# Fillers of one whole item per odd attention step, with tanh behind that step's exponentials

**Trace summary.** How to read it: one execution, slowest core, us unless ns; L and a number is a source line. 1 busy time by engine, 2 the same in 40 slices (tenths; PEclk the granted TensorE clock), 3 DMA queues, 4 the chain that set the end, 5 groups by cost and what they waited for, 6 DMA issues and landing times. The chain is left out here.

```text
span 2779.7 us, 47000 instructions
## 1 busy us (share of the span) xinstructions
PE 2633.4 (95%) x17294; PEld 943.7 (34%) x17294; DVE 1291.1 (46%) x2812; ACT 2132.9 (77%) x2370; POOL 543.2 (20%) x542
## 2 busy tenths in 40 slices
PE   6889999999999999999999999999999999999996
PEld 2223332333324333342333323333243333424233
DVE  3324445454444544445444454544445444454536
ACT  2877777777787777777877787777777777787881
POOL 2101122121222112121121221112121121221113
PEclk9999999999999999999999999999999999999998
DMA  4111021210202102121120202102021020211101
GB/s 150 47 45 61 24 82 31 58 59 20 92 21 77 47 21 85 32 74 39 35 79 24 85 29 74 50 13 92 27 79 39 21 92 24 78 36 54 26 9 38
DMA packets 81742, 144.08 MB, mean 52 GB/s; under 512 B 27584, under 2 KB 29504, under 8 KB 79424
## 3 DMA queue, kind: packets, MB, share of 16 engines
q1 hardware_dynamic: 79968, 139.81, 16.4%
q10 hardware_dynamic: 1504, 0.66, 0.1%
HBM read 88.48 MB, written 50.33 MB: 50 GB/s over the span
## 5 line engine op out<-in xcount | busy, mean ns | idle before, releaser
L567 ACT ACTIVATE probs<-psum 128x1024 f32<-128x1024 f32 x2048 | 1991.3, 1026 | 548.0 <-PE psum L978 547.2
L978 PE MATMUL psum<-probs,v 128*32 128x512 f32 x8192 | 987.5, 600 | 0.8 <-ACT probs L567 0.8
L978 PE MATMUL psum<-kstack,qstack 51*128 51x512 f16 x4096 | 673.5, 383 | 87.2 <-ACT probs L567 74.8
L978 PEld LDWEIGHTS psum<-kstack,qstack 51*128 51x128 f16 x4096 | 144.9, 93 | 825.9 <-ACT probs L567 483.5
L978 PEld LDWEIGHTS psum<-probs,v 128*32 128x32 f32 x8192 | 214.1, 109 | 512.5 <-issue 510.8
L478 POOL TENSOR_TENSOR ffn<-h,ffn 128x512 f16<-128x512 f32 x192 | 222.1, 1159 | 732.7 <-DVE ffn L737 631.4
L818 DVE STREAM_TRANSPOSE flipped<-psum 128x512 f32<-128x512 f32 x128 | 91.7, 716 | 364.8 <-PE psum L978 364.8
L692 DVE SCALAR_TENSOR_TENSOR tanh_out<-tanh_out,psum 128x512 f32<-128x512 f32 x192 | 130.5, 680 | 245.4 <-ACT tanh_out L548 245.4
L457 POOL TENSOR_TENSOR squares<-parts 128x512 bf16<-128x512 f16 x128 | 134.0, 1052 | 484.7 <-DVE parts L683 484.7
L978 PE MATMUL psum<-ffn,gateT 128*128 128x512 f16 x768 | 209.4, 382 | 8.5 <-DVE tanh_out L692 8.2
L683 DVE SCALAR_TENSOR_TENSOR parts<-psum,scales,parts 128x512 f16<-128x512 f32 x128 | 94.3, 736 | 253.8 <-ACT parts L539 253.7
(11 more groups left out here) (102 smaller groups left out, 1454.9 us busy)
## 6 DMA issues: line engine op xcount, KB each, us to landing
parts_dram<-parts SPq DMA_DIRECT2D x64, 512.0 KB, 2.8
qstack<-parts_dram SPq DMA_DIRECT2D x384, 64.0 KB, 2.1
kstack<-parts_dram SPq DMA_DIRECT2D x384, 64.0 KB, 2.1
x_pre<-in_x_t SPq DMA_DIRECT2D x17, 1024.0 KB, 5.0
x_res<-in_L_attn_x SPq DMA_DIRECT2D x16, 1024.0 KB, 5.2
out<-x_res SPq DMA_DIRECT2D x32, 512.0 KB, 2.7
kstack<-shift_parts SPq DMA_DIRECT2D x384, 4.0 KB, 1.7
ffn<-in_L_ffn_w_gate SPq DMA_DIRECT2D x1, 768.0 KB, 9.4
```

The lines of the kernel that those rows point to most:

```text
L567: nc.scalar.activation(probs[:, (STEPS * b + k) % SLOTS, 2 * pr:2 * pr + 2, :], scores[pr], ACT.Exp, scale=score_scale[par]).then_inc(prob ...
L978: return nc.tensor.matmul(o, lhsT, rhs, start=start, stop=stop)
```

**Starting point.**

| | before |
|---|---|
| time, median of 3 runs | 2783.86 us (2782.54 to 2784.75) |
| the profiled execution, its own time | 2781.8 us |
| its span in the profile | 2779.7 us |
| granted TensorE clock, mean | 0.994 |
| TensorE busy (matmul) | 2633.4 us, 95% |
| ScalarE busy | 2132.9 us, 77% |
| VectorE busy | 1291.1 us, 46% |
| GpSimd busy | 543.2 us, 20% |

**Task.**

```python
q = _split_heads(x @ Wq.T + bq)
k = _split_heads(x @ Wk.T + bk)
v = _split_heads(x @ Wv.T + bv)
scores = jnp.einsum('hbnd,hbmd->hbnm', k, q) * SCALE
attn = jax.nn.softmax(scores, axis=-1)
out = jnp.moveaxis(jnp.einsum('hbnm,hbmd->hbnd', attn, v), 0, 2).reshape(x.shape)
x = _layernorm(x + out @ Wo.T + bo)
gate, up = x @ wg.T, x @ wu.T
x = _layernorm(x + (jax.nn.silu(gate) * up) @ wd.T)
```

**Change tried.**

`FULL` is now a list of 32 blocks, one for each odd step, each of whole items: one qk or one out item, an x1T item with a qk item, a gate item with its up item (with a norm item ahead in two of them), one v or one down item. The last batch has such a list too (`POST_BLOCKS`: an empty first block, down items in halves); the first batch keeps the even layout, made by the new function `evenly`. For each item the plan notes whether it ends within 1250 ns of its step's fillers (`soon`): a gate item does, a qk item does not. ScalarE's operation is put after the second exponential of the same odd step if so, and after the second exponential of the next, even step if not; before, it came after the first exponential of the next step. The order keys of VectorE's and GpSimd's drains follow. No operation is added or removed.

```diff
-FULL = (some("qk", 0, 1, 2, 3) + some("out", 0, 1, 2, 3) + some("qk", 4, 5)
-        + some("x1T", 0, 1) + some("qk", 6) + some("x1T", 2, 3) + some("qk", 7) + gate_up(0, 1, 2)
-        + some("norm", 0) + gate_up(3, 4) + some("norm", 1) + gate_up(5, 6, 7, 8, 9, 10, 11)
-        + some("v", 0, 1, 2, 3) + some("down", 0, 1, 2, 3))
+FULL_BLOCKS = ([some("qk", j) for j in range(4)] + [some("out", j) for j in range(4)]
+               + [some("x1T", j) + some("qk", 4 + j) for j in range(4)]
+               + [some("norm", *{3: (0,), 5: (1,)}.get(g, ())) + gate_up(g) for g in range(2 * HCHUNKS)]
+               + [some("v", 0), some("v", 1), some("down", 0), some("v", 2), some("v", 3),
+                  some("down", 1), some("down", 2), some("down", 3)])
+FULL = [item for block in FULL_BLOCKS for item in block]
+
+
+def halves(kind, j):
+    half = COST[kind][0] // 2
+    return [[(kind, j, 0, half)], [(kind, j, half, 2 * half)]]
+
+
+POST_BLOCKS = ([[]] + [some("out", j) for j in range(4)] + [some("x1T", j) for j in range(4)]
+               + [gate_up(g) for g in range(2 * HCHUNKS)]
+               + [half for j in range(4) for half in halves("down", j)])
...
+def evenly(items, steps):
+
+    total = sum(COST[kind][0] * COST[kind][1] for kind, _ in items)
+    blocks = [[] for _ in range(steps // 2)]
+    at = 0
+    for kind, j in items:
+        count, cost = COST[kind]
+        where = [min(steps // 2 - 1, (at + cost * i + cost // 2) * (steps // 2) // total) for i in range(count)]
+        at += count * cost
+        for m in sorted(set(where)):
+            blocks[m].append((kind, j, where.index(m), count - where[::-1].index(m)))
+    return blocks
+
+
+SOON = 1250
...
+    def __init__(self, blocks, prepares):
+        self.items, self.pieces = [], [[] for _ in range(STEPS)]
+        self.starts, self.ends, self.soon = [], [], []
+        for m, block in enumerate(blocks):
+            took = 0
+            for kind, j, *part in block:
+                lo, hi = part or (0, COST[kind][0])
+                took += (hi - lo) * COST[kind][1]
+                if lo == 0:
+                    self.items.append((kind, j))
+                    self.starts.append(2 * m + 1)
+                    self.ends.append(0)
+                    self.soon.append(False)
+                n = len(self.items) - 1
+                self.ends[n], self.soon[n] = 2 * m + 1, took <= SOON
+                self.pieces[2 * m + 1].append((n, lo, hi))
+        items = self.items
...
-            at = max(at, self.ends[n] + (1.6 if kind in ("qk", "gate") else 1.0))
+            late = 0.5 if self.soon[n] else 1.5
+            at = max(at, self.ends[n] + {"qk": late + 0.55, "gate": late + 0.6, "up": 1.45}.get(kind, 1.0))
             dve.append((at, kind, j, n))
...
             if kind in ("qk", "gate"):
-                act.append((self.ends[n] + 1.0, kind, j, n))
+                act.append((self.ends[n] + late, kind, j, n))
...
-FULL_PLAN, PRE_PLAN, POST_PLAN = Plan(FULL, PREPARES), Plan(ONLY_PRE, PREPARES, PRE_STEPS), Plan(ONLY_POST, PREPARES[:-1])
+FULL_PLAN, PRE_PLAN, POST_PLAN = Plan(FULL_BLOCKS, PREPARES), Plan(evenly(ONLY_PRE, PRE_STEPS), PREPARES), Plan(POST_BLOCKS, PREPARES[:-1])
```

More of the change, by code:

```diff
@@ L106 @@
 PRE_STEPS = 52
-class Plan:
[L111 to L125, removed]
+def evenly(items, steps):
[10 more added lines that the diff above has]
+SOON = 1250
+class Plan:
+    def __init__(self, blocks, prepares):
[15 more added lines that the diff above has]
+        items = self.items
         self.unstarted = {p: sum(s < p for s in self.starts) for p in prepares}
@@ L1167, in everything @@
                             BATCHES - 1, w_parts)
-            first_plan = Plan(FIRST, [])
+            first_plan = Plan([[item] for item in FIRST], [])
             pe.wait_ge(weights_loaded, 32)
```

**Forecast.** The prediction took TensorE to bound the steady batches, its avoidable waits being scores waiting for their bank behind late exponentials. It summed 2784 - 110 + 5 = 2679 us, range 2655 to 2715.

**After the run.** The edit saved 2.3% of the run time.

The changed kernel took 2718.49 us (median of 4, 2717.21 to 2719.12) where the kernel before took 2783.2 us: ratio 0.9766, 95% interval 0.9749 to 0.9783. That is 64.7 us faster, and 3.5 us outside the predicted range on the slow side.

What follows compares the result with a forecast made beforehand.

Steps and rivals of the forecast that it cites:

- 110 us: TensorE's score waits at casts and tanh: 105 us over 14 full batches, about 5 us more in the first and last.
- the extra for paired tanh and for the first and last batch: Score waits: an estimated 0.8 us a full batch where two tanh sat together; about 5 us in first and last batch.
- 105 us: Score waits over 14 full batches: 8 casts at 0.39 us, 12 tanh at 0.30 us, plus 0.8 us each batch.
- the 0.05 us that the prediction allowed for: ScalarE: a 0.595 us tanh in an idle gap of about 0.54 us delays the next exponential some 0.05 us.
- The way to the other side: Tanh waits for its gate product or delays exponentials, casts gain nothing: 50 us more, 2834 us; chance of slower 0.03.
- 5 us for uneven steps ... and for ring waits: New layout: 5 us given back; a whole down item leaves ScalarE idle, at no cost to TensorE.

**Why the prediction was half right.**

**Main cause.** The gain comes from the place of ScalarE's casts and tanh behind a step's second exponential; what took about half of it back is one normalisation on VectorE that the new order of the fillers put ahead of a transpose that TensorE needs. In parts: the placement alone, with the layout of the kernel before, gave 2668.07 us where the kernel before took 2782.61 us: 114.5 us won. Whole items, with the v items ahead of the down items, gave 2658.22 us: 9.9 us more. The first down item, laid ahead of two v items, then cost 60.3 us: 2718.49 against 2658.22 us. (The 2718.49 us come from another series of runs; the kernel before took 2783.2 us there, 0.6 us more.)

**Right: what bounded the kernel, and what an operation between two exponentials costs.** The prediction held that TensorE loses 0.39 us at a cast and 0.30 us at a tanh, because scores wait for a bank whose exponential was pushed back, and that behind the second exponential they cost nothing. It put 110 us on it, with the extra for paired tanh and for the first and last batch. The placement alone measured 114.5 us, and taking it out of the changed kernel measured 115.8 us (2834.24 against 2718.49 us; the stops at the transpose are 7 us longer there, so that is not the placement's price alone). The mechanism is the forecast one, and not only the size: what the distances from scores to filler exceed 0.54 us by adds up to 104.8 us over the full batches of the kernel before, where the prediction had 105 us, and with the placement alone none of them exceeds it. Some of the rest was not foreseen: in the kernel before TensorE also waited 14 times, 8.2 us in all, for VectorE's gate product, which reads a bank of the ring, and with the placement alone these waits are gone.

**Right: the tanh would not wait for its gate product, nor TensorE for the tanh.** A tanh starts 0.12 us before the next step's scores (1419.16 and 1419.28), and the next exponential starts 0.43 us behind these scores (1419.71), as it does behind a cast (1401.67 and 1402.10); the 0.05 us that the prediction allowed for does not show. The way to the other side that the prediction named, TensorE paying the whole 0.595 us, did not happen.

**Wrong: "I give back 5 us for uneven steps ... and for ring waits".** This was the only price put on the new layout, and it looked at ScalarE and the ring of banks alone, a whole down item being "at no cost to TensorE". Measured, the new layout, whole items and early down item together, cost 50.4 us on top of the placement (2718.49 against 2668.07 us) and 51.6 us without it (2834.24 against 2782.61 us). The ring cost nothing that the wait list shows. What cost was an order on VectorE: the layout moved the first down item ahead of the last two v items, and with it a normalisation that needs GpSimd's `rstd`. GpSimd spends 27.5 us in two reductions over partitions just then, so VectorE stood 7.12 us, the segment's transpose behind it came late, and TensorE stopped 2.61 us and ran the next work at a lower clock. In one batch followed through the trace that is 4.27 us; 60.3 us over 14 full batches are 4.3 us each. The kernel before had room here, if little: in the batch that was looked at, the variances of its first down item came 1.55 us after GpSimd was free, and no wait of VectorE for `rstd` in the whole kernel was over 0.9 us.

**That it is the order on VectorE, and not the early down item itself,** is shown by two runs that agree. With the v items put back ahead of the down items the kernel took 2658.22 us. With TensorE's order untouched and only that normalisation moved behind the transpose on VectorE it took 2658.6 us. In both the mean granted clock is back at 0.994 or 0.995, from 0.985, and 14 of the 15 stops are gone. The Trainium skill's page "TensorE: Matmul & The Clock Gate", section "Architectural detail: the array is 16× 32×32, not 1× 128×128", says that the queues of ScalarE and VectorE are "strict FIFO" while TensorE's may pull weight loads ahead. The trace agrees for VectorE: a v drain (the operation that empties the bank of a v item) whose matmuls ran from 1485.86 to 1487.85 came only at 1494.35, after the normalisation that had waited from 1485.20 to 1492.32.

**The clock's share.** TensorE's waits on the transpose sum to 39.3 us in the changed kernel and 4.0 us with the v items put back, 35.3 us less, where the time fell by 60.3 us. The rest is busy time: the same 17294 matmuls keep TensorE busy 2606.4 us in the changed kernel and 2581.2 us with the v items put back, 25.2 us less. In the batch followed above the granted clock averages 0.57 over the 4 us after the idle stretch and is 1.00 on both sides; the products take 3.03 us to the next scores instead of 1.86 us. In the stretches of 1 us from 1496.80 to 1499.80 it is 0.50. The Trainium skill's page "TensorE: Matmul & The Clock Gate", in Part 1, has two levels of TensorE's clock, 1.2 and 2.4 GHz; the 0.50 of these stretches agrees with the lower one.

Still open: one wait of 3.4 or 4.0 us on the transpose in the last batch, which is left with the v items put back and with the normalisation moved; it was not pursued. Why whole items give 9.9 us is not shown either. From one batch's reductions to the next's the traces have 159.98 us on average with the placement alone and 159.58 us with whole items and the v items first, so by these two traces some 6 us of it lie in the 14 full batches, and the rest in the first and the last.

**What to carry to other kernels.**

When fillers are reordered on the bounding engine, follow the drains that move with them on the engines behind: in this kernel one early wait in VectorE's order held up everything after it, a step that the bounding engine needs included. Put a wait on a slow, shared engine behind the work that frees a buffer, not ahead of it. And extra work on an engine that feeds a double buffer belongs after the last item of the pair, if the engine is idle there as ScalarE was here, and not between the two.

**What the runs showed of the hardware.**

A reduction over partitions of a tile of one or two columns takes up about 13.7 us of GpSimd's time (1461.81 to 1475.49, and 1475.49 to 1489.32, each with the small operation ahead of it), though its record in the profile is 0.37 or 0.38 us; the rest stands as idle time put down to "issue". And an idle time of TensorE of 2.1 to 2.9 us was followed by the lower clock in all 14 full batches: the 4 us after it had a mean granted clock of 0.57 to 0.62, which in the batch followed above added about 1.6 us to the 2.6 us of the stop.
